# Four graph layers on one core: column spreads as transposes, epsilon on VectorE, norms and last tile in pieces

**Profiler page.** One profiled execution on the slowest core, in us unless ns is written; L12 is line 12 of the kernel. 1 busy time (PEld: TensorE's weight loads), 2 busy tenths in 40 slices (PEclk: granted clock), 3 DMA queues, 4 the chain that ended last, 5 costly groups with the idle time before them and its releaser, 6 DMA issues.

```text
span 431.4 us, 6508 instructions
## 1 busy us (share of the span) xinstructions
PE 413.5 (96%) x2473; PEld 360.5 (84%) x2473; DVE 334.6 (78%) x716; ACT 251.6 (58%) x389; POOL 11.1 (3%) x29
## 2 busy tenths in 40 slices
PE   7999999999999999999999999999999999999990
PEld 5888888888989889889898986887888888868890
DVE  5889898797786797797887467687597995585886
ACT  6685875853845656646657444314767884236962
POOL 1000000000000000000000000102000000000001
PEclk9999999999999999999999999999999999999996
DMA  8967758547357277175383223245457540000001
GB/s 296 366 204 257 253 206 294 186 130 275 108 195 242 79 267 243 57 262 196 109 258 120 74 76 120 74 146 180 154 177 200 183 157 2 0 2 0 2 0 74
DMA packets 25279, 67.15 MB, mean 156 GB/s; under 512 B 2144, under 2 KB 2208, under 8 KB 25248
## 3 DMA queue, kind: packets, MB, share of 16 engines
q1 hardware_dynamic: 25104, 66.71, 46.2%
q10 hardware_dynamic: 144, 0.02, 0.0%
HBM read 65.94 MB, written 0.79 MB: 155 GB/s over the span
## 4 chain that ended last, share of the span: by engine, by line
PE 87%; DVE 7%; ACT 3%; issue 1%; POOL 1%; DMA 0%; POOLq 0%; DVEq 0%; ACTq 0%
PE heads_ps L1425 27%; PE acc_ps L1455 26%; PE heads_ps L1540 12%; PE acc_ps L1480 4%; PE acc_ps L1425 3%; PE heads_ps L1595 2%; PE heads_ps L1824 2%; PE misc_ps L1569 2%; PE misc_ps L1487 2%; PE misc_ps L1510 1%; PE acc_ps L1712 1%; POOL rstd L833 1%; PE acc_ps L1487 1%; PE heads_ps L1802 1%; DVE w_lo L859 1%
## 5 line engine op out<-in xcount | busy, mean ns | idle before, releaser
L859 DVE TENSOR_TENSOR w_lo<-w_raw,w_hi 128x2304 fp32r<-128x2304 f32 (+1 forms) x48 | 109.4, 2287 | 19.0 <-ACT w_hi L539 19.0
L539 ACT ACTIVATE w_hi<-w_raw 128x2304 fp32r<-128x2304 f32 (+1 forms) x48 | 91.3, 1909 | 17.9 <-PE heads_ps L1425 13.5
L1425 PE MATMUL heads_ps<-w_hi,xt_hi 128*128 128x512 f32 x216 | 63.5, 357 | 0.0
L1425 PE MATMUL heads_ps<-w_hi,xt_lo 128*128 128x512 f32 x216 | 62.1, 350 | 0.0
L1425 PE MATMUL heads_ps<-w_lo,xt_hi 128*128 128x512 f32 x216 | 61.6, 348 | 0.0
L1455 PE MATMUL acc_ps<-w_hi,z_hi 128*128 128x512 f32 x216 | 47.4, 341 | 0.0
L1455 PE MATMUL acc_ps<-w_lo,z_hi 128*128 128x512 f32 x216 | 46.5, 337 | 0.0
L981 DVE SCALAR_TENSOR_TENSOR z<-heads_ps,bias_one,z 128x256 f32<-128x256 f32 x64 | 27.7, 478 | 24.2 <-ACT z L600 24.2
L1455 PE MATMUL acc_ps<-w_hi,z_lo 128*128 128x512 f32 x216 | 46.4, 337 | 0.0
L1455 PEld LDWEIGHTS acc_ps<-w_lo,z_hi 128*128 128x128 f32 x216 | 36.8, 188 | 4.8
L1455 PEld LDWEIGHTS acc_ps<-w_hi,z_lo 128*128 128x128 f32 x216 | 36.8, 188 | 4.8
(11 more groups left out here) (211 smaller groups left out, 675.3 us busy)
## 6 DMA issues: line engine op xcount, KB each, us to landing
w_raw<-in_L_gnn_W SPq DMA_DIRECT2D x32, 1152.0 KB, 5.6
w_raw<-in_L_gnn_W SPq DMA_DIRECT2D x16, 768.0 KB, 4.4
homes<-in_L_gnn_a_src SPq DMA_DIRECT2D x9, 384.0 KB, 5.0
homes<-in_L_gnn_a_dst SPq DMA_DIRECT2D x9, 384.0 KB, 6.4
w_raw<-in_L_gnn_W SPq DMA_DIRECT2D x6, 384.0 KB, 6.1
xb<-in_L_gnn_b SPq DMA_DIRECT2D x6, 384.0 KB, 5.4
homes<-in_L_gnn_att_src SPq DMA_DIRECT2D x4, 256.0 KB, 4.3
homes<-in_L_gnn_att_dst SPq DMA_DIRECT2D x4, 256.0 KB, 5.5
```

The source lines that it names most:

```text
L539: act.activation(w_hi[:, u % SLOTS, 0:size], w_raw[:, u % RAWS, 0:size], ACT.Copy).then_inc(split_hi, 1)
L859: dve.tensor_tensor(w_lo[:, j, 0:size], w_raw[:, u % RAWS, 0:size], w_hi[:, j, 0:size].bitcast(F32), ALU.subtract).then_inc(split_lo, 1)
L1425: ins = pe.matmul(to[:, q:q + size], x_part[:, k, tile_k], w_part[:, o + q:o + q + size], start=opens and not (shared and t == 1 and n == ...
```

**Starting point.**

| what | value |
|---|---|
| median of 3 runs | 433.28 us (433.09 to 434.04) |
| the profiled execution's own time | 433.22 us |
| its span in the profile | 431.4 us |
| PE (TensorE) busy | 413.5 us, 96% |
| DVE (VectorE) busy | 334.6 us, 78% |
| ACT (ScalarE) busy | 251.6 us, 58% |
| POOL (GpSimd) busy | 11.1 us, 3% |
| chain that ended last | PE 87%, DVE 7%, ACT 3%, issue 1%, POOL 1% |
| granted TensorE clock, mean | 0.991 |

**Reference program.**

```python
def gat_layer(x, W, a_s, a_d, b, edge_index, concat):
    h = (x @ W).reshape(n, H, C)
    alpha_s = jnp.einsum('nhc,hc->nh', h, a_s)
    alpha_d = jnp.einsum('nhc,hc->nh', h, a_d)
    e = jax.nn.leaky_relu(alpha_s[src] + alpha_d[dst], NEG_SLOPE)
    m = jax.ops.segment_max(e, dst, num_segments=n)
    e = jnp.exp(e - m[dst])
    denom = jax.ops.segment_sum(e, dst, num_segments=n)
    alpha = e / (denom[dst] + EPS)
    msg = h[src] * alpha[:, :, None]
    out = jax.ops.segment_sum(msg, dst, num_segments=n)
...
x = _layernorm(x + _L0_gnn_ref(x, ...), axis=-1)   # 8 heads of 768, then 1 of 768
x = _layernorm(x + _L1_gnn_ref(x, ...), axis=-1)   # graph convolution
x = _layernorm(x + _L2_gnn_ref(x, ...), axis=-1)   # 4 heads of 512, then 1 of 768
x = _layernorm(x + _L3_gnn_ref(x, ...), axis=-1)   # 12 heads of 64, residual product, relu
```

**Modification.** Every `spread_column` is a transpose of the broadcast column in place of a product with the identity. The spreads of the last layer's first three pairs of heads wait for three of the four score copies and no longer for all of them. VectorE adds epsilon to the variance, where GpSimd did. The norms behind the two second attentions write x in two pieces of columns, with a signal of its own for the first (256 and 512 columns in the first norm, 512 and 256 in the second); the products and the transposes behind them begin at the first piece, and the transposed tile of the last layer is copied in two parts with a signal each. The last output tile is normalised and stored in two halves of 384 columns.

```diff
--- before.py
+++ after.py
@@ -298,6 +298,8 @@
         eps_added = sem("eps_added")
         rstd_ready = sem("rstd_ready")
         x_ready = sem("x_ready")
+        x_begun = sem("x_begun")
+        part_turned = sem("part_turned")
         xb_ready = sem("xb_ready")
         w3_ready = sem("w3_ready")
         count_turned = sem("count_turned")
@@ -379,6 +381,13 @@
             return [(0, 4, acc_ps[:, 2 * BANK:3 * BANK].rearrange("p (k n) -> p k n", k=4)),
                     (4, 2, misc_ps[:, 0:2 * P].rearrange("p (k n) -> p k n", k=2))]
 
+        def tile_parts(t):
+
+            if t == 0:
+                return [(0, 4, acc_ps[:, 0:BANK].rearrange("p (k n) -> p k n", k=4)),
+                        (4, 2, acc_ps[:, BANK:D].rearrange("p (k n) -> p k n", k=2))]
+            return tile_pieces(t)
+
         def h_home(a):
 
             if a == H0 or a == H0 + 1 + H2:
@@ -401,6 +410,9 @@
         def parts_of(a):
 
             return sum(b < a for b in parted)
+
+
+        outputs = [(0, 0, D), (1, 0, D // 2), (1, D // 2, D // 2)]
 
         def pair_of(L, i):
             return L.pair + i * L.pairs
@@ -499,10 +511,10 @@
             load_vectors(H0 + 5, l2_as2, l2_ad2, 0)
             for n in range(u + 11, len(halves)):
                 load_half(n)
-            for t in range(T):
-                sp.wait_ge(x_ready, T * 3 + t + 1)
-                sp.dma_start(out[t * P:(t + 1) * P, :], x_nat[:, t, :]).then_inc(stored, 16)
-            sp.wait_ge(stored, 16 * T)
+            for n, (t, q, size) in enumerate(outputs):
+                sp.wait_ge(x_ready, T * 3 + n + 1)
+                sp.dma_start(out[t * P:(t + 1) * P, q:q + size], x_nat[:, t, q:q + size]).then_inc(stored, 16)
+            sp.wait_ge(stored, 16 * len(outputs))
 
         @block.scalar
         def _(act):
@@ -768,10 +780,9 @@
             act.activation(count_t[:, :, :].rearrange("p t n -> p (t n)"), misc_ps[:, :], ACT.Copy)\
                 .then_inc(count_t_ready, 1)
             for t in range(T):
-                act.wait_ge(tile_turned, T + t + 1)
-                for k, blocks, ps in tile_pieces(t):
-                    ins = act.activation(xt3[:, k:k + blocks, t * P:(t + 1) * P], ps, ACT.Copy)
-                ins.then_inc(xt3_ready, 1)
+                for n, (k, blocks, ps) in enumerate(tile_parts(t)):
+                    act.wait_ge(part_turned, 2 * t + n + 1)
+                    act.activation(xt3[:, k:k + blocks, t * P:(t + 1) * P], ps, ACT.Copy).then_inc(xt3_ready, 1)
             for t in range(T):
                 for b in range(2):
 
@@ -826,9 +837,6 @@
 
             def rstd_of(l):
                 for t in range(T):
-                    pool.wait_ge(var_ready, T * l + t + 1)
-                    pool.tensor_scalar(var_eps[:, t:t + 1], mean_var[:, t, 1:2], LN_EPS, None, ALU.add)\
-                        .then_inc(eps_added, 1)
                     pool.wait_ge(eps_added, T * l + t + 1)
                     pool.tensor_tensor(rstd[:, t:t + 1], var_eps[:, t:t + 1], minus_half[:, t:t + 1], ALU.pow)\
                         .then_inc(rstd_ready, 1)
@@ -1011,6 +1019,8 @@
                 dve.wait_ge(stats_ready, moment_count[0])
                 dve.bn_aggr(mean_var[:, t, :], stats[:, t, :, :].rearrange("p c s -> p (c s)"))\
                     .then_inc(var_ready, 1)
+                dve.wait_ge(var_ready, T * l + t + 1)
+                dve.tensor_scalar(var_eps[:, t:t + 1], mean_var[:, t, 1:2], LN_EPS, None, ALU.add).then_inc(eps_added, 1)
 
             def normalise(l, t):
                 dve.wait_ge(rstd_ready, T * l + t + 1)
@@ -1134,8 +1144,11 @@
 
                 def scaled_norm(t):
                     dve.wait_ge(rstd_ready, T * l + t + 1)
-                    dve.tensor_scalar(x_nat[:, t, :], whole(t), mean_var[:, t, 0:1], rstd[:, t:t + 1],
-                                      ALU.subtract, ALU.mult).then_inc(x_ready, 1)
+
+                    split = BANK if l else 2 * P
+                    for cols, signal in ((slice(0, split), x_begun), (slice(split, D), x_ready)):
+                        dve.tensor_scalar(x_nat[:, t, cols], whole(t)[:, cols], mean_var[:, t, 0:1], rstd[:, t:t + 1],
+                                          ALU.subtract, ALU.mult).then_inc(signal, 1)
 
                 for t in range(T):
                     for c in range(2):
@@ -1373,8 +1386,10 @@
             for t in range(T):
                 add3(1, t)
                 variance(3, t)
-            for t in range(T):
-                normalise(3, t)
+            for t, q, size in outputs:
+                dve.wait_ge(rstd_ready, T * 3 + t + 1)
+                dve.tensor_scalar(x_nat[:, t, q:q + size], y[:, t, q:q + size], mean_var[:, t, 0:1], rstd[:, t:t + 1],
+                                  ALU.subtract, ALU.mult).then_inc(x_ready, 1)
 
 
         @block.tensor
@@ -1484,7 +1499,7 @@
                     ins.then_inc(sum_done, 1)
 
             def spread_column(ps, column):
-                return pe.matmul(ps, column.broadcast_to([P, P]), ident[:, :], start=True, stop=True)
+                return pe.transpose(ps, column.broadcast_to([P, P]), ident[:, :])
 
             def spread_scores(a):
                 if a - 1 in seconds:
@@ -1642,6 +1657,16 @@
                         ins = pe.transpose(ps[:, k, :], x_nat[:, t, (first + k) * P:(first + k + 1) * P], ident[:, :])
                 ins.then_inc(tile_turned, 1)
 
+            def turn_parts(t):
+                for n, (first, blocks, ps) in enumerate(tile_parts(t)):
+                    if n:
+                        pe.wait_ge(x_ready, T * 2 + t + 1)
+                    else:
+                        pe.wait_ge(x_begun, T + t + 1)
+                    for k in range(blocks):
+                        ins = pe.transpose(ps[:, k, :], x_nat[:, t, (first + k) * P:(first + k + 1) * P], ident[:, :])
+                    ins.then_inc(part_turned, 1)
+
             def turn_pair(p):
                 for k in (2 * p, 2 * p + 1):
                     for t in range(T):
@@ -1704,8 +1729,9 @@
 
             keep_warm(misc_ps[:, :], WARM_NORM)
             for s in range(T):
-                pe.wait_ge(x_ready, s + 1)
                 for p in range(XP):
+                    if p < 2:
+                        pe.wait_ge(x_ready if p else x_begun, s + 1)
                     for c in range(2):
                         k = 2 * p + c
 
@@ -1783,12 +1809,15 @@
                     ins = pe.transpose(misc_ps[:, o:o + P], count[:, d, s * P:(s + 1) * P], ident[:, :])
             ins.then_inc(count_turned, 1)
             keep_warm(acc_ps[:, 0:BANK], WARM_NORM)
-            turn_tile(0, 2)
+            turn_parts(0)
             pe.wait_ge(count_t_ready, 1)
-            turn_tile(1, 2)
+            turn_parts(1)
 
             def spread3(p):
+
                 if p == 0:
+                    pe.wait_ge(score3_ready, 2 * T - 1)
+                if p == KU:
                     pe.wait_ge(score3_ready, 2 * T)
                 if p >= 2:
                     pe.wait_ge(masked3, 2 * T * (p - 1))
@@ -1827,8 +1856,9 @@
 
             pe.wait_ge(w3_ready, 1)
             for t in range(T):
-                pe.wait_ge(xt3_ready, t + 1)
                 for k in range(KD):
+                    if k in (0, 4):
+                        pe.wait_ge(xt3_ready, 2 * t + k // 4 + 1)
                     ins = product3(wide_ps(t, k // KU)[:, k % KU, :], t, k, w3[:, k, :])
                     if k % KU == KU - 1:
                         ins.then_inc(ft3_done, 1)
```

**Outcome.** The edit saved 1.1% of the run time.

The changed kernel takes 428.50 us (median of 4 runs, 428.3 to 429.34) against 433.18 us for the kernel before: 4.7 us less, ratio 0.9893 with a 95% interval of 0.9873 to 0.9913. The forecast was 429.3 us.

What follows compares the result with a forecast made beforehand. TensorE was taken to bound the kernel (96% busy, 87% of the chain that ended last). Heads 3.1 + last layer's start 0.8 + norms 0.2 - end 0.1 = 4.0 us, so 429.3 us; range 428.3 to 430.9 us.

Steps and rivals of the forecast that it cites:

- The heads' spreads: Attention heads: 14 two-tile spreads go from four instructions to two transposes, each saving 0.22 us of TensorE's list: 3.1 us.
- The strongest rival: Heads: weight splits on VectorE and ScalarE set the pace, saved spreads become waits: 432.7 us; no chance of its own given.
- The last layer's start: Last layer's first pair of spreads: 0.44 us less work and a start some 0.35 us earlier, together 0.8 us.
- The rest of the last layer: Last layer after its first logits: ScalarE works almost without a gap, so the other saved spread instructions count nothing.
- The norms: Norms: epsilon on VectorE saves GpSimd's operation and a hand-over; 0.2 us in all.
- The step that failed: Norms: epsilon on VectorE saves 0.1 to 0.2 us where nothing else holds.
- the products behind it held by TensorE's own list: First norm: the products behind it are already held by TensorE's own list, so no gain was counted there.
- The end: Last output tile: halves shrink the last store but add an instruction and an issue; 0.1 us of loss.
- epsilon's delay ahead of the scaling of tile 0: End: VectorE's epsilon addition comes ahead of the first tile's scaling and pushes it back by 0.15 us.
- the power on GpSimd would be held by VectorE's scaling: End: GpSimd's power will be held as long as before while VectorE scales the first tile, so nothing is gained.

**Why the prediction was right.**

The change made the kernel 4.7 us faster (433.18 to 428.50 us) where 4.0 us was forecast, and the main cause is the one forecast: TensorE bounds the heads, and each spread of a score column takes 0.22 us of its list as two transposes where it took 0.44 us as four product instructions. With the heads' 14 spreads changed and nothing else, the kernel took 430.31 us against 433.26 us.

- **The heads' spreads: right, a little small.** The forecast was 3.1 us, 0.22 us for each of 14 spreads. The stages that hold them are 2.16 and 1.25 us shorter, 3.4 us together. The first of these stages differs by up to 0.65 us between executions of kernels with the same spreads there; its means over the five profiled kernels with transposes and the three with products are 2.0 us apart, which would make 3.2 us. The chain that ended last runs over TensorE nearly all the way through both stages, and the two spreads in the second attentions, where VectorE waited for them, are worth 0.27 to 0.28 us each. The strongest rival, put at 432.7 us, was that the splits of the weights on VectorE and ScalarE set the pace, so that each saved spread turns into a wait. (The terms that it names, two spreads, 0.8 us at the last layer's start and 0.1 us of loss at the end, would make about 432.1 us.) With the heads' spreads alone changed the kernel is 2.95 us faster, so they don't set it. But they are near: in the profiled execution of that kernel a block of weights was waited for 2.37 us, and 0.57 us of the gain was missing there. The Trainium skill, TensorE: Matmul & The Clock Gate, section Terms, says that the transpose mode is four times faster for fp32; here a spread of two tiles became two times faster, and the measured factor decides.
- **The last layer's start: right, 1.0 us where 0.8 us was forecast.** From its first product to its first mask the layer takes 3.45 us where it took 4.47 us. Transposes alone give 0.52 us of it, the wait for three score copies instead of four gives 0.57 us with the spreads still products. The forecast had the first spreads start 0.35 us earlier and take 0.44 us less. By the chain they start 0.30 us earlier and take 0.45 us less, and what it left out is 0.27 us more: where TensorE stopped for the fourth copy, eight products took 1.17 us of the chain, and 0.90 us where it did not stop.
- **The rest of the last layer: right in kind.** It was forecast that the other spreads there give nothing, since ScalarE works almost without a gap. With the last layer's spreads alone as transposes the stretch from first mask to the additions of tile 1 went from 25.34 to 25.20 us, for 2.2 us less of instructions on TensorE (20 x 0.11).
- **The norms: right in sum, wrong in parts.** The forecast was 0.2 us, the three norms together are 0.3 us shorter (-0.17, -0.18 and +0.03). The step that failed is that epsilon on VectorE saves time or costs none in each of them. In the second norm it gives 0.18 us, nearly all of it in its first tile, where VectorE stands idle until GpSimd's power is done (from the start of the variance to the scaling 1.04 us, where it was 1.20 us). In the third norm tile 0's result was ready long before VectorE came to it, so epsilon for tile 1 only stood ahead of the scaling: putting it back on GpSimd made that norm 0.23 us shorter. The pieces of columns hid this by as much. In the first norm the forecast had the products behind it held by TensorE's own list and gave the pieces nothing; the 0.17 us there are theirs, since they stay when epsilon goes back to GpSimd.
- **The end: the sign right, the size and the reason not.** 0.1 us of loss was forecast, for one more instruction and one more store of the halved tile. The end is 0.23 us longer. With a whole last tile it takes the same (10.34 and 10.36 us), so the halves are not the reason; with epsilon on GpSimd it is 0.30 us shorter, of which half lies behind the last scaling, where the instructions of the two are the same. (The medians of the two, 428.50 and 428.59 us, are too close to show any of this.) The forecast counted epsilon's delay ahead of the scaling of tile 0, and missed that the same addition for tile 0 stands in front of tile 1's additions: from there to tile 1's variance VectorE takes 0.24 us more. That the power on GpSimd would be held by VectorE's scaling was right: it took 0.91 us and ended 0.40 us behind that scaling. But from tile 1's variance to its scaling nothing is lost: it takes 1.43 us where it took 1.52 us.

Added up by the trace, with the 25.20 us that this stretch of the last layer took in the two kernels that have it unchanged and kept the clock up: 3.41 + 1.02 + 0.14 + 0.32 - 0.23 = 4.66 us. The profiled execution gained 0.9 us less than that, since its clock fell, and is the slowest of its four runs. That the sum meets the 4.7 us between the medians so closely is partly luck, as its first term can be off by some tenths.

**What to carry to other kernels.**

When TensorE bounds a stage, count its instructions: an fp32 product with the identity that only spreads or moves a column is four instructions for two tiles, a transpose of the broadcast column two, and each of the 28 saved instructions was worth about 0.11 us of the time here. The same saving where another engine runs without a gap is worth only what it brings the start of that engine forward: 24 saved instructions gave 0.5 us at the start of a layer and 0.14 us in all the rest of it. Before a small operation moves to a busier engine, look for places where the other engine's result was early anyway: there it only pushes back what stands behind it.

**What the runs showed of the hardware.**

GpSimd's power on 128 values takes 0.54 to 0.57 us alone and far longer beside some VectorE operations. The changed kernel, second norm (start us, us, engine, line):

```profile
291.54 1.76 DVE L867 TENSOR_TENSOR w_lo<-w_raw,w_hi 128x1536 fp32r<-128x1536 f32 x1
291.55 2.15 POOL L841 TENSOR_TENSOR rstd<-var_eps,minus_half 128x1 f32<-128x1 f32 x1 [5.36 <-DVE var_eps L1023]
```

It started 0.01 us after VectorE's subtraction of two SBUF tensors and ended 0.40 us behind its end, 2.15 us in all; beside an addition that reads PSUM (at 420.92 us) it took 0.54 us. Beside the scaling of 128x768 values from SBUF to SBUF (0.67 us, at 423.01 us) it took 0.91 us, and it too ended 0.40 us behind it. The Trainium skill, SBUF — State Buffer, section SBUF: two separate sides, says that the two engines share a pair of ports as an exclusive lock, which a VectorE operation with two SBUF inputs takes for its whole length against a GpSimd operation that reads SBUF; by that rule, the trace agrees (2.15 us against 0.54 us). That fits what epsilon's way over VectorE gave in this second tile of the norm, next to nothing, as the power is held either way (2.04 us in the kernel before, ended 0.43 us behind the same subtraction), and from the start of the variance to the scaling the tile takes 2.67 us where it took 2.69 us.

The granted clock of TensorE fell to 0.5, the lower of its two levels (1.2 GHz), from about 399.6 to about 403 us of one execution, in the middle of the last layer, and cost 0.86 us (26.06 against 25.20 us). Before it fell TensorE had been busy 0.04 us of the microsecond from 397.18 us and without a gap from 398.18 us on. In the execution of the kernel with a whole last tile TensorE was busy by the same amounts at the same distance from the layer's first mask, to 0.01 us in each microsecond, and the clock stayed at 1.00. What decides between the two stays open. Of the eight kernels profiled, the four with transposes in the last layer have this gap, and one of them shows the fall; the four with products there were busy 0.25 us of the same microsecond, and none shows it. That is too few executions to say whether the thinner work has a part in it.
